# A second buffer for the halves of u, and the squares of the second pair placed ahead of the first half

**Profiler page.** The page is one execution under the profiler, slowest core; times in us unless marked ns, Lnnn a source line. Parts: engine busy times, 40 slices in busy tenths (PEclk is TensorE's granted clock), DMA queues, the critical chain, the costliest instruction groups (busy, mean ns, idle before and its releaser), DMA issues. The chain is left out here.

```text
span 4563.6 us, 100047 instructions
## 1 busy us (share of the span) xinstructions
PE 4091.3 (90%) x38872; PEld 3630.7 (80%) x38872; DVE 3353.1 (73%) x5217; ACT 2925.8 (64%) x4904; POOL 1979.6 (43%) x1572
## 2 busy tenths in 40 slices
PE   4499999999999999958999999999999998599999
PEld 1488888888888888848888888888888887477777
DVE  8588878787878787757877777777777776466664
ACT  4566666666666666746767666666666665565664
POOL 7244434343434344423434343434343444556664
PEclk6799999999999999979999999999999999799999
DMA  8300000000000000020000000000000000322220
GB/s 315 124 29 29 29 30 29 30 29 30 29 30 29 30 29 29 25 92 24 29 29 29 29 29 29 29 29 29 30 29 30 29 29 22 138 78 86 85 88 37
DMA packets 108673, 220.99 MB, mean 48 GB/s; under 512 B 10760, under 2 KB 11272, under 8 KB 107272
## 3 DMA queue, kind: packets, MB, share of 16 engines
q1 hardware_dynamic: 108176, 214.25, 13.3%
HBM read 146.97 MB, written 67.24 MB: 47 GB/s over the span
## 5 line engine op out<-in xcount | busy, mean ns | idle before, releaser
L502 PE MATMUL l_ring<-l_u_hi,l_wi_lo 128*128 128x256 f32 x4608 | 1324.9, 288 | 47.2 <-DVE l_u_lo L929 33.1
L502 PE MATMUL l_ring<-l_u_lo,l_wi_hi 128*128 128x256 f32 x4608 | 1302.4, 283 | 0.0
L502 PE MATMUL l_ring<-l_u_hi,l_wi_hi 128*128 128x256 f32 x4608 | 1301.2, 282 | 0.0
L502 PEld LDWEIGHTS l_ring<-l_u_hi,l_wi_lo 128*128 128x128 f32 x4608 | 880.6, 191 | 70.1 <-issue 33.8
L502 PEld LDWEIGHTS l_ring<-l_u_lo,l_wi_hi 128*128 128x128 f32 x4608 | 881.0, 191 | 12.5
L502 PEld LDWEIGHTS l_ring<-l_u_hi,l_wi_hi 128*128 128x128 f32 x4608 | 879.3, 191 | 0.0
L981 DVE SCALAR_TENSOR_TENSOR l_xc<-l_raw,l_prm,l_xc 128x256 f32<-128x256 f32 x1536 | 748.4, 531 | 110.3 <-ACT l_xc L757 92.1
L1166 POOL TENSOR_TENSOR l_g<-l_g 128x512 f32<-128x512 f32 (+2 forms) x384 | 340.4, 887 | 921.6 <-ACT l_g L818 901.6
L1137 POOL TENSOR_TENSOR l_rhs<-l_cum,l_small 32x1024 fp32r<-32x1024 f32 x256 | 485.3, 1896 | 260.9 <-PE l_wide L564 187.2
L502 PE MATMUL l_ring<-l_wo_hi,l_g_lo 128*128 128x512 f32 x1024 | 413.2, 403 | 23.1 <-DVE l_g_lo L1033 14.3
L502 PE MATMUL l_ring<-l_wo_hi,l_g_hi 128*128 128x512 f32 x1024 | 406.5, 397 | 0.0
(11 more groups left out here) (172 smaller groups left out, 8217.9 us busy)
## 6 DMA issues: line engine op xcount, KB each, us to landing
l_hn<-h_scratch SPq DMA_DIRECT2D x64, 512.0 KB, 4.0
l_res<-h_scratch SPq DMA_DIRECT2D x128, 256.0 KB, 3.8
h_scratch<-l_res SPq DMA_DIRECT2D x128, 256.0 KB, 2.1
m_rows<-in_x SPq DMA_DIRECT2D x16, 1024.0 KB, 9.5
h_scratch<-m_rows SPq DMA_DIRECT2D x16, 1024.0 KB, 7.2
f_x<-in_x SPq DMA_DIRECT2D x16, 1024.0 KB, 6.8
f_h<-h_scratch SPq DMA_DIRECT2D x16, 1024.0 KB, 8.5
out<-f_x SPq DMA_DIRECT2D x64, 256.0 KB, 2.0
```

The lines of the kernel that those rows point to most:

```text
L502: last = nc.tensor.matmul(out, a, c, start=(k == 0), stop=(k == n - 1))
```

**Timings so far.**

| | us |
|---|---|
| time before, median of 3 (4567.15 to 4571.12) | 4570.46 |
| profiled execution, its own time | 4565.36 |
| its span in the profile | 4563.6 |
| TensorE (PE) busy | 4091.3 (90%) |
| VectorE (DVE) busy | 3353.1 (73%) |
| ScalarE (ACT) busy | 2925.8 (64%) |
| GpSimd (POOL) busy | 1979.6 (43%) |

**Task.**

```python
h = _layernorm(h, ln_w, ln_b)                 # u
zxbcdt = u @ in_w.T
z, xBC, dt = split(zxbcdt)
dt = softplus(dt + dt_bias)
xBC = silu(causal_conv4(xBC) + conv_b)
xh, Bm, Cm = split(xBC)
# scan over tokens: state = exp(dt*A) * state + dt*x B^T ; y = state C
y = y + D * xh
y = y * silu(z)
y = y * rsqrt(mean(y * y) + EPS) * rms_w
h = y @ out_w.T + res
```

**Modification.**

`v` stays the buffer of the first half of u. `dtx` and `dty`, the step sizes' two buffers of [128, 256], become one tensor `dtxy`, and the second half of u goes through it. The waits follow: the second half's read no longer waits for the subtraction of the first half, but for the step sizes' last use (`s_vr`); the step sizes wait for the subtractions of u. In ScalarE's list the squares of the second pair stand ahead of the read of the first half of u, not behind it.

```diff
--- before.py
+++ after.py
@@ -358,8 +358,9 @@
         bti = sb("bti", [NS, TB // CH, P])
         cti = sb("cti", [NS, TB // CH, P])
         dt = sb("dt", [P, 2, TB])
-        dtx = sb("dtx", [P, TB])
-        dty = sb("dty", [P, TB])
+        dtxy = sb("dtxy", [P, 2, TB])
+        dtx, dty = dtxy[:, 0, :], dtxy[:, 1, :]
+        u_half = (v, dtxy)
         cum = sb("cum", [P, 2, TB])
         lhs = sb("lhs", [P, TB // CH, P], F32R)
         rhs = sb("rhs", [P, 2, NH, CH], F32R)
@@ -704,29 +705,32 @@
                     act.wait_ge(s_bc, 2 * i)
                 for half in halves:
                     act.wait_ge(s_ut, 2 * i + half + 1)
-                    act.wait_ge(s_ulo, 2 * i + half)
+                    act.wait_ge(s_ulo, 2 * i)
+                    if half:
+                        act.wait_ge(s_vr, 3 * i)
                     for k in range(2):
                         d = 2 * half + k
                         nc.scalar.activation(
-                            v[:, k, :], wide[:, 0, (2 * half + k) * TB:(2 * half + k + 1) * TB], ACT.Identity,
+                            u_half[half][:, k, :], wide[:, 0, (2 * half + k) * TB:(2 * half + k + 1) * TB], ACT.Identity,
                             bias=prm_sb[:, C_LNB + d:C_LNB + d + 1], scale=prm_sb[:, C_LNW + d:C_LNW + d + 1]
                         ).then_inc(s_utev if k == 1 else s_v, 1)
                     act.wait_ge(s_utev, 2 * i + half + 1)
-                    nc.scalar.activation(u_hi[:, 2 * half:2 * half + 2, :], v[:], ACT.Identity).then_inc(s_uhi, 1)
+                    nc.scalar.activation(u_hi[:, 2 * half:2 * half + 2, :], u_half[half][:], ACT.Identity).then_inc(s_uhi, 1)
 
             def step_exp(b, s):
 
                 i = NB * b + s
                 act.wait_ge(s_in, NG * i + 1)
                 act.wait_ge(s_vr, 3 * i)
-                nc.scalar.activation(dtx[:], ring[:, bank(s - 1, USE_P[0]), 0:TB], ACT.Identity,
+                act.wait_ge(s_ulo, 2 * (i + 1))
+                nc.scalar.activation(dtx, ring[:, bank(s - 1, USE_P[0]), 0:TB], ACT.Identity,
                                      bias=prm_sb[:, C_DTB:C_DTB + 1]).then_inc(s_xb, 1)
                 act.wait_ge(s_xb, i + 1)
-                nc.scalar.activation(dty[:], dtx[:], ACT.Abs).then_inc(s_abs, 1)
+                nc.scalar.activation(dty, dtx, ACT.Abs).then_inc(s_abs, 1)
                 act.wait_ge(s_abs, i + 1)
-                nc.scalar.activation(dty[:], dty[:], ACT.Exp, scale=-1.0).then_inc(s_exp, 1)
+                nc.scalar.activation(dty, dty, ACT.Exp, scale=-1.0).then_inc(s_exp, 1)
                 act.wait_ge(s_exp, i + 1)
-                nc.scalar.activation(dty[:], dty[:], ACT.Ln, bias=1.0).then_inc(s_ln, 1)
+                nc.scalar.activation(dty, dty, ACT.Ln, bias=1.0).then_inc(s_ln, 1)
 
             def conv_in(b, s, c):
 
@@ -851,9 +855,9 @@
                 high_g(b, s, 1)
                 if n1:
                     conv_in(*nxt, 4)
+                square_g(b, s, 1)
                 if n2:
                     u_read(*ahead(b, s, 2), (0,))
-                square_g(b, s, 1)
                 if n1:
                     silu_x(*nxt, 3)
                 if n2:
@@ -926,7 +930,7 @@
                 for half in range(2):
                     dve.wait_ge(s_uhi, 2 * i + half + 1)
                     k = slice(2 * half, 2 * half + 2)
-                    nc.vector.tensor_tensor(u_lo[:, k, :], v[:], u_hi[:, k, :].bitcast(F32),
+                    nc.vector.tensor_tensor(u_lo[:, k, :], u_half[half][:], u_hi[:, k, :].bitcast(F32),
                                             ALU.subtract).then_inc(s_ulo, 1)
 
             def steps(b, s):
@@ -934,10 +938,10 @@
                 i = NB * b + s
                 p = s % 2
                 dve.wait_ge(s_ln, i + 1)
-                nc.vector.scalar_tensor_tensor(out=dt[:, p], in0=dtx[:], scalar=0.0, in1=dty[:], op0=ALU.max,
+                nc.vector.scalar_tensor_tensor(out=dt[:, p], in0=dtx, scalar=0.0, in1=dty, op0=ALU.max,
                                                op1=ALU.add).then_inc(s_dt, 1)
                 dve.wait_ge(s_dt, i + 1)
-                nc.vector.tensor_scalar(dtx[:], dt[:, p], a_neg, None, ALU.mult).then_inc(s_a, 1)
+                nc.vector.tensor_scalar(dtx, dt[:, p], a_neg, None, ALU.mult).then_inc(s_a, 1)
                 dve.wait_ge(s_rhs, at_least_0(2 * NPAIR * (i - 1)))
                 dve.wait_ge(s_a, i + 1)
                 for j in range(NPAIR):
@@ -951,11 +955,11 @@
                 i = NB * b + s
                 p = s % 2
                 dve.wait_ge(s_cum, i + 1)
-                nc.vector.tensor_copy(dtx[:].bitcast(F32R), cum[:, p]).then_inc(s_vr, 1)
+                nc.vector.tensor_copy(dtx.bitcast(F32R), cum[:, p]).then_inc(s_vr, 1)
                 dve.wait_ge(s_vr, 3 * i + 1)
-                nc.vector.tensor_scalar(dtx[:], dtx[:], const(K_LOW, 1), None, ALU.mult).then_inc(s_vr, 1)
+                nc.vector.tensor_scalar(dtx, dtx, const(K_LOW, 1), None, ALU.mult).then_inc(s_vr, 1)
                 dve.wait_ge(s_vr, 3 * i + 2)
-                nc.vector.tensor_tensor(cum[:, p], cum[:, p], dtx[:], ALU.subtract).then_inc(s_vr, 1)
+                nc.vector.tensor_tensor(cum[:, p], cum[:, p], dtx, ALU.subtract).then_inc(s_vr, 1)
 
             def stationary_sums(b, s):
                 i = NB * b + s
```

**Effect.**

| | before | after |
|---|---|---|
| median, us | 4569.54 (4567.15 to 4571.12, 4 runs) | 4469.23 (4467.85 to 4471.63, 4 runs) |
| span of the profiled execution, us | 4563.6 | 4466.4 |
| PE busy, us | 4091.3 | 4057.8 |

What follows compares the result with a forecast made beforehand. The prediction took TensorE, busy 90% of the span, to bound the kernel. Removing its waits of 0.8 and 0.28 us was counted as 1.0 us a block for some 62 blocks, about 62 us, giving 4508 us, range 4485 to 4540.

Steps and rivals of the forecast that it cites:

- the two waits: TensorE at a block's end: 0.78 us for GpSimd's sums, then 0.28 us for the last SiLU of x; both to go.
- What bounds it: Whole stage: TensorE, busy 90% of the span, bounds it; at a block's end it waits 0.78 us for GpSimd's sums.
- Squares placed first remove TensorE's wait for the sums: Block's end: squares start 1.58 us earlier, sums end about 1048.3, before TensorE asks at 1049.2; the 0.8 us go.
- The second buffer removes ScalarE's 1.50 us: Block's end: without ScalarE's wait for v, the last SiLU ends near 1049.6 instead of 1051.1; TensorE's 0.28 us goes.
- I count 1.0 us a block for some 62 blocks, about 62 us: Gain summed over the blocks of both layers, nearly all on the path, as TensorE's remaining work shifts whole.
- The way to a slower kernel: Block's end: sums hold VectorE's taps 2.98 us, delaying SiLU and next reads; about 0.3 us lost per block, near 4590 us.

**Why the prediction was wrong.**

I forecast 4508 us (4485 to 4540) and measured 4469.23: the direction and the removal of the two waits held, the size did not, and one part of the gain, the clock, was not in the forecast at all.

- *What bounds it.* The forecast was that TensorE paces the blocks, and that at a block's end it stands for GpSimd's sums of the squares. Right, and shown from the other side: with everything changed but the sums held back, so that they ended about 2 us later, the kernel took 4608.84 us and TensorE stood 1.38 us for them.
- *Squares placed first remove TensorE's wait for the sums.* Right: they start 1.6 us earlier and the sums end 0.6 us before TensorE asks.
- *The second buffer removes ScalarE's 1.50 us, and with them TensorE's 0.28 us for the last SiLU.* The times came out (the SiLU ends 7.35 us after the start of the transposes of u, 8.95 before). But that wait stood in 13 of the 49 blocks inside sequences, and the forecast told each part's effect as if it did not need the other. The second buffer alone took 4578.67 us (before 4571.28), as TensorE then stood 1.13 us for the sums; the squares moved alone took 4606.17, as the sums held VectorE's taps, the single buffer passed that on to the SiLU, and TensorE stood 1.66 us for it. Each part alone leaves the wait that the other removes, and makes it longer.
- *"I count 1.0 us a block for some 62 blocks, about 62 us."* This is the step that failed: the term was too small, and it had nothing for the clock (next point). The ordinary blocks inside sequences gained 1.28 us each. On average the matmul after the wait for the sums starts 0.97 us earlier (the bracket says 0.79, since it counts from a modelled matmul end), the transposes of x another 0.28 (0.11 as the product of the sums, L605, gets shorter, 0.17 behind it, where the last SiLU stood in the way), and 0.03 comes later. Taken for all 49 blocks inside sequences, that is 13.6 us more than I counted.
- *What was missing.* Nine blocks took 56.99 us before, and 53.98 after: beside the 1.28 us each, 1.73 us went with a stretch in which TensorE's clock was at half, 15.6 us in all. The forecast put this at nothing; the block whose rows it used was one of the nine, but its clock was not among the rows. At the 13 turns of the loop over sequences an interval gained 1.42 us, 5.4 us more than 1.0 each. 62 + 13.6 + 15.6 + 5.4, with 1.3 at the change of layer, is 98 us between the first block and the last; the spans differ by 97.2, as the part behind the last block takes 0.8 us more. Without the clock's part the kernel would have taken about 4488 us, inside the forecast range; with it, it falls below.
- *The way to a slower kernel: the sums hold VectorE's taps, and these the last SiLU.* The taps are held, by 1.6 us (4.33 against 2.71), but nothing waits for them: with two buffers the second half of u is read without waiting for VectorE. With the single buffer the same 1.6 us is what made the kernel slower.

**The main cause of the 100 us:** TensorE no longer stands for other engines at the end of a block, about 1.3 us in each of 63 intervals (82 us), and so no longer drops to half clock behind these waits, 15.6 us more. It takes both parts: the squares' earlier place takes away the wait for the sums, and the second buffer keeps their new place from coming back as a wait for the SiLU. Of the 36 us that the 98 are above the forecast, 20 are the larger gain of each interval and 15.6 the clock. That the clock hangs on the wait was tried both ways: with the sums held back, 26 of 49 blocks were lengthened by such a stretch; with the squares first, a single buffer and the last SiLU ahead of the second half's read (4535.49 us), TensorE's wait was split into three of about half a microsecond, and none was.

The Trainium skill, "SBUF — State Buffer", section "SBUF: two separate sides", says that VectorE and GpSimd share one pair of ports as an exclusive lock: an operation of VectorE with two inputs in SBUF and one of GpSimd that reads there exclude each other, for a whole instruction. The traces agree: the subtraction took 1.78 us beside the sums and 0.68 without, and the taps grew by 1.62 us once the sums moved beside them. The cost did not go away with the change; it moved to where VectorE had slack.

The Trainium skill, "TensorE: Matmul & The Clock Gate", section "What's actually happening", says that the chip halves TensorE's clock by how busy the engine has been. The traces agree that less work comes before a lower clock: in the kernel before and in the three changed ones that show them, all 80 stretches at half clock inside sequences, the first block of each layer left out, begin within 2.2 us after the end of TensorE's wait at a block's end, and they came back when only a wait was put back.

What stays open: what besides the wait decides on the half clock. In the kernel before, 34 of the 49 blocks had the wait for the sums alone (0.78 to 0.96 us) and no such stretch; of the 13 with 0.28 us for the SiLU behind it, nine had one and four had none (the other two, the first of each layer, wait elsewhere). A wait for VectorE in the middle of a block (0.8 to 1.2 us, before the second of the products on L564 in the second pair) is in the kernels before and after, and no half clock follows it, so the length of one wait does not decide it. At 11 of the loop's 13 turns TensorE has a wait that nothing explains in the profile ("issue"); it fell from 3.87 to 3.32 us on average, and why was not tried.

**What to carry to other kernels.**

Where two waits lie one behind the other on the engine that sets the pace, a fix of either can measure as nothing or as a loss, and both together as more than their sum; follow what a moved piece of work will overlap with before pricing it alone. When the pacing engine is TensorE, look at the granted clock behind a short wait and take the interval of every block, not of one: with half clock behind it, the waits of 1.07 us in a block of the kernel before cost 3.0 us. And where an operation of VectorE with two operands must run beside GpSimd's work, as the taps and the subtraction did here, place it where VectorE has time to spare.

**What the runs showed of the hardware that was not expected.**

In a stream in which TensorE is busy 90% of the time, waits of 1.07 to 1.66 us at the end of a block went, in part of the blocks, with a stretch at half clock behind them, which lengthened the block by 1.5 to 1.8 us: in 17 of 49 blocks with one wait of 1.13 us, in 26 with 1.38, and in 28 with 1.66. In the kernel before it was nine of the 13 blocks where 0.79 us for the sums and 0.28 us for the SiLU stood one behind the other, and none of the 34 with the first wait alone. Three waits of about 0.5 us, spread over 6 us, were followed by none. Two powers of two columns on GpSimd took 1.88 us beside VectorE's taps, where one took 0.70 us in the kernel before.
